# Moving every fourth read-out product of a selective scan from VectorE to GpSimd

## What was changed

GpSimd makes the read-out product of the units u with u % 4 == 2, 16 of the 64. Their rows of C go to DRAM beside the rows of B, and SyncE's queue broadcasts each back into one of two row buffers in SBUF. TensorE spreads the other 48 rows of C, and adds the products in an order in which a GpSimd unit's comes behind its successor's (0, 1, 3, 2, 4, 5, 7, 6, ...).

```diff
+POOL_EVERY, POOL_AT = 4, 2
+POOL_READS = SCAN_UNITS // POOL_EVERY
+def on_pool(u):
+    return u % POOL_EVERY == POOL_AT
+DVE_READS = [u for u in range(SCAN_UNITS) if not on_pool(u)]
+ADDS = [v for u in range(SCAN_UNITS) if not on_pool(u) for v in ((u, u - 1) if u and on_pool(u - 1) else (u,))]
+ADD_AT = {u: k + 1 for k, u in enumerate(ADDS)}
+READ_AT = {u: k + 1 for k, u in enumerate(DVE_READS)}
...
+        c_row = xi[:].rearrange("p k b n -> p (k b n)")[:, -2 * N:].rearrange("p (j n) -> p j n", n=N)
...
+            def c_row_of(m):
+                u = POOL_EVERY * m + POOL_AT
+                b, n = u // DS, u % DS
+                if m == 0:
+                    sp.wait_ge(conv_done, NH * B)
+                if m >= 2:
+                    sp.wait_ge(pool_read, m - 1)
+                sp.dma_start(c_row[:, m % 2], bc_d[DS + n, b * N:(b + 1) * N].partition_broadcast(P)
+                             ).then_inc(row_c_in[m % 2], 16)
...
-                sp.dma_start(b_d[:, b * N:(b + 1) * N], dbl[16:32, b * N:(b + 1) * N]).then_inc(b_out[b], 16)
+                sp.dma_start(bc_d[:, b * N:(b + 1) * N], dbl[16:48, b * N:(b + 1) * N]).then_inc(b_out[b], 16)
...
+            def pool_read_of(m):
+                u = POOL_EVERY * m + POOL_AT
+                pool.wait_ge(row_c_in[m % 2], 16 * (m // 2 + 1))
+                pool.wait_ge(scanned, u + 1)
+                if m:
+                    pool.wait_ge(y_added, ADD_AT[u - POOL_EVERY])
+                nc.gpsimd.tensor_tensor(read_out[:, u % 4, :].rearrange("p (k n) -> p k n", n=N),
+                                        state[:, u % 4, :].rearrange("p (k n) -> p k n", n=N),
+                                        c_row[:, m % 2:m % 2 + 1, :].to_broadcast([P, NH, N]),
+                                        ALU.mult).then_inc(pool_read, 1)
+            def drive_and_read(u):
+                drive_of(u)
+                if u >= 3 and on_pool(u - 3):
+                    pool_read_of((u - 3) // POOL_EVERY)
...
             for u in range(DS, SCAN_UNITS):
-                drive_of(u)
+                drive_and_read(u)
+            pool_read_of(POOL_READS - 1)
...
-                nc.scalar.copy(dbl[:, b * N:(b + 1) * N], ps[0:32, b, :]).then_inc(dbl_done, 1)
+                nc.scalar.copy(dbl[:, b * N:(b + 1) * N], ps[0:48, b, :]).then_inc(dbl_done, 1)
...
-                if u >= 4:
-                    dve.wait_ge(read_full, u - 3)
+                if u >= 4 and on_pool(u):
+                    dve.wait_ge(pool_read, u // POOL_EVERY)
+                elif u >= 4:
+                    dve.wait_ge(read_full, READ_AT[u - 4])
...
             for u in range(SCAN_UNITS):
                 scan_of(u)
-                if u:
+                if u and not on_pool(u - 1):
                     read_of(u - 1)
...
             def add_y(u):
-                pe.wait_ge(read_full, u + 1)
+                if on_pool(u):
+                    pe.wait_ge(pool_read, u // POOL_EVERY + 1)
+                else:
+                    pe.wait_ge(read_full, READ_AT[u])
...
-                if u % DS == DS - 1:
-                    pe.wait_ge(y_added, u + 1)
+                if ADD_AT[u] % DS == 0:
+                    pe.wait_ge(y_added, ADD_AT[u])
                     pe.sem_inc(y_full, 1)
...
-            for u in range(SCAN_UNITS):
+            for u in ADDS:
                 if u % DS == 0:
                     start_y(u // DS)
                 add_y(u)
-                if u + 2 < SCAN_UNITS:
-                    spread_c(u + 2)
+                if not on_pool(u) and READ_AT[u] + 1 < len(DVE_READS):
+                    spread_c(READ_AT[u] + 1)
```

More of the change, by code:

```diff
@@ L242, in tower_kernel @@
         dbl_mem = sb("dbl_mem", [P, 2, SPAN], F32, mam)
-        dbl = dbl_mem[0:32].rearrange("p k n -> p (k n)")
+        dbl = dbl_mem[0:48].rearrange("p k n -> p (k n)")
         c_stack = sb("c_stack", [P, T], BF16, mam)
@@ L321, in tower_kernel @@
         part_d = dram("part_d", [B, 2, 3, P, N], BF16)
-        b_d = dram("b_d", [DS, T])
+        bc_d = dram("bc_d", [2 * DS, T])
         route_d = dram("route_d", [T, ROUTE])
@@ L365, in tower_kernel @@
         row_b_in = [sem(f"row_b_in{j}") for j in range(ROW_PAIRS)]
+        row_c_in = [sem(f"row_c_in{j}") for j in range(2)]
+        pool_read = sem("pool_read")
         c_full = sem("c_full")
@@ L463, in rows_of @@
                     sp.wait_ge(b_out[b], 16)
-                sp.dma_start(b_row[:, k % ROW_PAIRS], b_d[n:n + 2, b * N:(b + 1) * N].partition_broadcast(P)
+                sp.dma_start(b_row[:, k % ROW_PAIRS], bc_d[n:n + 2, b * N:(b + 1) * N].partition_broadcast(P)
                              ).then_inc(row_b_in[k % ROW_PAIRS], 16)
+            def c_row_of(m):
[7 more added lines that the diff above has]
+                             ).then_inc(row_c_in[m % 2], 16)
             for b in range(B):
                 sp.wait_ge(dbl_done, b + 1)
-                sp.dma_start(b_d[:, b * N:(b + 1) * N], dbl[16:32, b * N:(b + 1) * N]).then_inc(b_out[b], 16)
+                sp.dma_start(bc_d[:, b * N:(b + 1) * N], dbl[16:48, b * N:(b + 1) * N]).then_inc(b_out[b], 16)
                 if b == 1:
@@ L472, in _ @@
                         rows_of(k)
+                    c_row_of(0)
             for k in range(ROW_PAIRS, SCAN_UNITS // 2):
                 rows_of(k)
+                if k % 2:
+                    c_row_of((k - 3) // 2)
+            c_row_of(POOL_READS - 1)
             sp.wait_ge(y_done, B)
@@ L1118, in read_of @@
             def read_of(u):
-                dve.wait_ge(c_full, u + 1)
+                j = READ_AT[u] - 1
+                dve.wait_ge(c_full, j + 1)
                 dve.wait_ge(scanned, u + 1)
                 if u >= 4:
-                    dve.wait_ge(y_added, u - 3)
+                    dve.wait_ge(y_added, ADD_AT[u - 4])
                 nc.vector.tensor_tensor(read_out[:, u % 4, :].rearrange("p (k n) -> p k n", n=N),
                                         state[:, u % 4, :].rearrange("p (k n) -> p k n", n=N),
-                                        ps[:, 6 + u % 2:7 + u % 2, :].to_broadcast([P, NH, N]),
+                                        ps[:, 6 + j % 2:7 + j % 2, :].to_broadcast([P, NH, N]),
                                         ALU.mult).then_inc(read_full, 1)
@@ L1474, in _, with spread_c @@
             pe.wait_ge(diag_done, 1)
-            def spread_c(u):
+            def spread_c(j):
+                u = DVE_READS[j]
                 b, n = u // DS, u % DS
-                if u >= 2:
-                    pe.wait_ge(read_full, u - 1)
-                if u == 0:
+                if j >= 2:
+                    pe.wait_ge(read_full, j - 1)
+                if j == 0:
                     pe.wait_ge(c_done, 4)
@@ L1487, in spread_c @@
                     pe.wait_ge(late_mid_done, 2 * (B - 2))
-                mm(ps[:, 6 + u % 2, :], pick_sb[:, n, :], c_stack[:, b * N:(b + 1) * N], start=True,
+                mm(ps[:, 6 + j % 2, :], pick_sb[:, n, :], c_stack[:, b * N:(b + 1) * N], start=True,
                    stop=True).then_inc(c_full, 1)
```

## The computation

```python
dt = softplus(dbl[..., :dt_rank] @ W_dt + b_dt)
A = -exp(A_log)
def step(h, inp):
    dt_t, B_t, C_t, x_t = inp
    dA = exp(dt_t[..., None] * A)
    h = h * dA + (dt_t * x_t)[..., None] * B_t[:, None, :]
    y_t = einsum('bds,bs->bd', h, C_t)          # the read-out
    return (h, y_t)
_, ys = lax.scan(step, h0, xs)
y = (swapaxes(ys, 0, 1) + xc * D) * silu(z)
out = einsum('bld,dm->blm', y, W_out)
```

## The kernel as it stood

| | before |
|---|---|
| median of three runs | 724.26 us |
| the profiled execution's own time | 724.99 us |
| its span | 723.2 us |
| DVE (VectorE) busy | 511.6 us, 71% |
| PE (TensorE matmul) busy | 467.5 us, 65% |
| POOL (GpSimd) busy | 282.5 us, 39% |
| ACT (ScalarE) busy | 269.5 us, 37% |
| mean granted TensorE clock | 0.831 |

### Its profile

How to read it: one execution, slowest core, us unless ns; L and a number is a source line. 1 busy time by engine, 2 the same in 40 slices (tenths; PEclk the granted TensorE clock), 3 DMA queues, 4 the chain that set the end, 5 groups by cost and what they waited for, 6 DMA issues and landing times. The chain is left out here.

```text
span 723.2 us, 5897 instructions
## 1 busy us (share of the span) xinstructions
PE 467.5 (65%) x1819; PEld 225.6 (31%) x1819; DVE 511.6 (71%) x904; ACT 269.5 (37%) x407; POOL 282.5 (39%) x208
## 2 busy tenths in 40 slices
PE   0413437988988574966667576766768378817990
PEld 0201102223333433322222222222225246616870
DVE  1861845887843567979999997999997747792430
ACT  0220304555655160788432233433330633411320
POOL 5730000100000405249685574766751720024872
PEclk9955755999999775858998788999999659955995
DMA  7143352130000001344333224233102940021234
GB/s 196 31 110 105 97 127 72 22 69 2 2 1 1 15 0 15 56 77 108 87 79 67 59 80 136 69 87 74 44 0 95 385 108 0 1 58 29 44 43 69
DMA packets 33989, 49.18 MB, mean 68 GB/s; under 512 B 9368, under 2 KB 21665, under 8 KB 32033
## 3 DMA queue, kind: packets, MB, share of 16 engines
q1 hardware_dynamic: 26870, 40.13, 20.5%
q0 software_dynamic: 4784, 7.22, 5.4%
q10 hardware_dynamic: 2306, 1.48, 0.7%
HBM read 41.03 MB, written 8.67 MB: 69 GB/s over the span
## 5 line engine op out<-in xcount | busy, mean ns | idle before, releaser
L586 POOL TENSOR_TENSOR drive<-dtx,b_row 128x1024 f32<-128x1024 f32 x64 | 150.5, 2357 | 76.0 <-DVE state L1114 66.2
L1503 PE MATMUL ps<-read_out,id_f 128*128 128x512 f32 x256 | 133.7, 647 | 69.1 <-DVE read_out L1124 69.1
L1114 DVE TENSOR_TENSOR_SCAN state<-ps,drive 128x1024 f32<-128x1024 f32 x64 | 145.9, 2280 | 5.3 <-ACT ps L786 5.3
L786 ACT ACTIVATE ps<-dt,a_neg 128x511 f32<-128x511 f32 x128 | 82.9, 681 | 132.6 <-DVE state L1114 123.6
L1023 DVE TENSOR_REDUCE nmax<-ps 128x1 f32<-128x512 f32 x128 | 82.8, 687 | 49.7 <-PE ps L1359 48.4
L1503 PEld LDWEIGHTS ps<-read_out,id_f 128*128 128x128 f32 x256 | 47.0, 200 | 147.4 <-DVE read_out L1124 111.0
L720 ACT ACTIVATE probs_mem<-ps 128x1024 f32<-128x1024 f32 x64 | 62.8, 1024 | 57.6 <-PE ps L1377 56.8
L1124 DVE TENSOR_TENSOR read_out<-state,ps 128x1024 f32<-128x1024 f32 x64 | 76.3, 1193 | 0.2 <-PE ps L1488 0.2
L1359 PE MATMUL ps<-k_stack,q_stack 99*128 99x512 bf16 x128 | 56.2, 451 | 27.9 <-DMA k_stack<-cb_row 14.3
L1377 PE MATMUL ps<-q_stack,k_stack 102*128 102x512 bf16 x128 | 41.1, 411 | 14.3 <-DMA q_stack<-nmax_row 14.1
L514 POOL TENSOR_SCALAR vare<-mv 128x4 f32<-128x4 f32 x20 | 4.9, 243 | 101.2 <-DVE mv L881 100.7
(11 more groups left out here) (260 smaller groups left out, 791.9 us busy)
## 6 DMA issues: line engine op xcount, KB each, us to landing
b_row<-b_d SPq DMA_DIRECT2D x32, 512.0 KB, 4.9
w_sb<-w SPq DMA_DIRECT2D x8, 1024.0 KB, 12.9
part_d<-qk_part SPq DMA_DIRECT2D x3, 768.0 KB, 6.7
probs_mem<-key_d SPq DMA_DIRECT2D x4, 512.0 KB, 6.5
q_stack<-part_d SPq DMA_DIRECT2D x3, 384.0 KB
k_stack<-part_d SPq DMA_DIRECT2D x3, 384.0 KB
odd_d<-zero_sb SPq DMA_DIRECT2D x1, 1024.0 KB, 5.2
route_d<-xn SPq DMA_DIRECT2D x1, 1024.0 KB, 5.3
```

The lines of the kernel that those rows point to most:

```text
L586: nc.gpsimd.tensor_tensor(drive[:, u % 4, :].rearrange("p (k n) -> p k n", n=N), dtx[:, :, b * N:(b + 1) * N], b_row[:, u // 2 % ROW_PAIRS ...
L786: ins = nc.scalar.activation(ps[:, 2 * (u % 2) + half, 1:], dt[:, half, b * N + 1:(b + 1) * N], ACT.Exp, scale=a_neg[:, half, n:n + 1])
L1114: nc.vector.tensor_tensor_scan(state[:, u % 4, :], ps[:, 2 * (u % 2):2 * (u % 2) + 2, :].rearrange("p k n -> p (k n)"), drive[:, u % 4, :] ...
L1503: ins = mm(ps[:, 4 + half, :], id_f[:], read_out[:, u % 4, half * N:(half + 1) * N], start=False, stop=True, skip_group_check=True)
```

## Measured

Faster: a run takes 0.53% less time than it did.

The changed kernel took 718.98 us (median of 18 runs, 715.64 to 722.58), the kernel before, in the same comparison, 723.85 us (18 runs, 717.99 to 726.53). The ratio is 0.9947, with a 95% interval of 0.9928 to 0.9966: faster, by 2.5 to 5.2 us. The predicted 711.7 us and its range (707.5 to 716.5) were missed; the kernel gained under half of what was forecast.

A forecast was written before the change was run, and what follows sets the result against it. The prediction took VectorE to bound the scan: 17.8 us saved, less 1.1 for a decay wait, 1.1 at the closing gate and 3 at sequence boundaries, gave 12.6 us and a time of 711.7 us, range 707.5 to 716.5.

The forecast's parts named there:

- VectorE bounds the scan, and 16 products of 1.11 us fewer save 17.8 us: Scan on VectorE: scan 2.20 us plus read-out product 1.11, no gap; removing 16 of 64 products saves 17.8 us.
- GpSimd, at 5 x 2.357 us for every 12.1 us, stays below VectorE: GpSimd beside the scan: five products take 11.8 us per four units, against VectorE's 12.1; nearly full, four buffers allow drift.
- The opposite outcome that had been named: GpSimd's state products beside scans taking 3.0 us, not 2.36: 80 need 240 us, kernel about 737 us; given little chance.
- At the three boundaries between sequences the late add makes the gate wait about 1 us more each, 3 us in sum, and at the end 1.1 us are not gained: Gates: late adds of units 14, 30, 46 cost 3 us; unit 62 added after 63 forfeits the last 1.1 us.
- A wait for a decay grows by 1.1 us: VectorE in the scan: one 3.8 us wait, where ScalarE issues DMAs at a fixed time, grows by 1.1 us.
- Nothing was put down for VectorE's preparation of dt and dtx inside the scan: VectorE's dt and dtx operations in the scan: the prediction's sum holds no term for them.

## Afterwards

### Why the prediction was wrong

The main cause: the change gave back 6.9 us of its gain in front of four instructions, the gate multiplications at the end of each sequence. Their waits grew from 3.4 to 10.3 us. TensorE had to add GpSimd's product of unit 14, 30, 46 or 62 behind the last read-out product of the sequence, although it had been ready for some 4 to 13 us, and the gate needs both adds. With the adds put back in the order of the units at these four places alone, and everything else as changed, the gates waited 3.4 us and the kernel took 711.43 us against 724.32 (ratio 0.9821, 0.9788 to 0.9855), where the change itself had 0.9947 (0.9928 to 0.9966), and 0.9917 (0.9879 to 0.9954) in a second comparison.

The forecast was a net gain of 12.6 us, and the terms read from the traces give 6.3. The 6.3 us that are missing are 2.8 in the waits of the gates, 2.4 in a cost that had been put at nothing, and 1.1 in the waits for decays. Together they make 718.0 us of the forecast of 711.7; none of the three alone would have carried it out of its range (707.5 to 716.5).

Point by point:

- *VectorE bounds the scan, and 16 products of 1.11 us fewer save 17.8 us.* Right. Scans and read-outs kept their durations (2275 and 1192 ns in the mean), 48 read-outs remained, and no scan waited for a drive or for a product of GpSimd.
- *GpSimd, at 5 x 2.357 us for every 12.1 us, stays below VectorE.* Right. Its product of a state took 2357 ns, what a drive took in the kernel before (the drives themselves took 2385 in the mean after the change), and GpSimd still sat idle for 42 us ahead of its 80 products. With its products cut to 8 of 512 columns the gates still waited 9.7 us. The opposite outcome that had been named, products of 3.0 us and 737 us in all, did not show in any trace.
- *At the three boundaries between sequences the late add makes the gate wait about 1 us more each, 3 us in sum, and at the end 1.1 us are not gained.* This is the step that failed most, by the size of its first term: 3 us were forecast for the boundaries, and 5.8 measured. The mechanism was named, but priced with adds of 1.98 us, TensorE's time at 2.4 GHz. The first boundary agreed (0.79 us of new wait). At the two others the wait was 3.27 and 2.40 us, where before it was 0.66 and nothing. There the add of the last read-out took 3.78 and 3.59 us; the granted clock was 0.50 (the 1.2 GHz level) and 0.66 in the 5 us around it, and TensorE had stood idle for 8.28 and 3.29 us before. At the third place the kernel before ran at 1.00, with read-outs at an even 3.31 us; after the change VectorE does two scans on end there, and TensorE, which takes the ready product of unit 46 only later, pauses. With all adds in the order of the units it adds that product in the pause, the clock was 1.00 and the last add took 1.99 us. At the second place the clock was 0.50 before too, but only one add stood in front of the gate. The end came out as forecast (2.75 us of wait before, 3.88 after). Together the two terms were 6.9 us instead of 4.1.
- *A wait for a decay grows by 1.1 us.* It happened twice, since there are two such places: the waits were 1.5 and 3.8 us before (5.3 in sum) and 2.60 and 4.87 after. The prediction had counted one. Each grew by about the 1.1 us of one read-out product. The forecast put the wait down to ScalarE issuing DMAs at a fixed time, and that time is not fixed: the scan that waited longest began 119.3 us behind the first scan before, and 115.4 us after.
- *Nothing was put down for VectorE's preparation of dt and dtx inside the scan* (the step sizes, and their products with x, for the two later sequences), and no reason was given. This step failed too, and cost 2.4 us: the four pairs of operations, two of them in the scan, took 12.4 us before and 14.8 after. GpSimd's fuller schedule brings it. The two operations, whose inputs both lie in SBUF, take 1.22 us where GpSimd is idle, and inside the scan they end about 1.1 us after the GpSimd instruction that was under way at their start.

The two groups in the changed kernel, 310 to 560 us:

```profile
L1143 DVE TENSOR_TENSOR dtx<-dt,xc 128x1024 f32<-128x1024 f32 x4 | 9.0, 2241 | 0.1
L1141 DVE TENSOR_TENSOR dt<-dt,dtx 128x1024 f32<-128x1024 f32 x4 | 5.8, 1444 | 1.6 <-ACT dt L826 1.6
```

and with GpSimd's products cut to 8 columns:

```profile
L1142 DVE TENSOR_TENSOR dt<-dt,dtx 128x1024 f32<-128x1024 f32 x4 | 7.8, 1947 | 1.6 <-ACT dt L827 1.6
...
L1144 DVE TENSOR_TENSOR dtx<-dt,xc 128x1024 f32<-128x1024 f32 x4 | 4.9, 1225 | 0.1
```

VectorE's timeline in the changed kernel shows how, against GpSimd's row of three products on end:

```profile
393.50 1.68 DVE L1141 TENSOR_TENSOR dt<-dt,dtx 128x1024 f32<-128x1024 f32 x1
395.21 3.26 DVE L1143 TENSOR_TENSOR dtx<-dt,xc 128x1024 f32<-128x1024 f32 x1
```

```profile
389.43 7.96 POOL L618 TENSOR_TENSOR drive<-dtx,b_row 128x1024 f32<-128x1024 f32 x3
```

GpSimd's three end at 397.39 and VectorE's second operation at 398.47. GpSimd was held up as well: the third of its three took 3.34 us, where 2.36 is usual. Before, GpSimd had one product under way there (392.00 to 394.36 us) and none behind it, so that only the first operation was held up:

```profile
392.89 2.55 DVE L1091 TENSOR_TENSOR dt<-dt,dtx 128x1024 f32<-128x1024 f32 x1
395.48 1.23 DVE L1093 TENSOR_TENSOR dtx<-dt,xc 128x1024 f32<-128x1024 f32 x1
```

The Trainium skill says of this (page "SBUF — State Buffer", section "SBUF: two separate sides") that VectorE and GpSimd share a pair of ports as an exclusive lock, which a VectorE instruction with two SBUF inputs contends for only against a GpSimd instruction that reads SBUF, and that the loser waits for the whole instruction. The traces agree: the second operation took 3.26 us against a GpSimd product and 1.22 without one, and with GpSimd's products cut to 8 columns the four pairs took 12.7 us again. The scans and the read-outs, which read one of their operands from PSUM, show no such wait (2275 and 1192 ns in the mean, 2280 and 1193 before).

The sum in the traces is -17.8 + 6.9 + 2.2 + 2.4 = -6.3 us, and the scan stage shrank by 6.6 us (233.5 to 226.9), by 5.8 us in a second trace of the changed kernel. The medians differ by 4.9 us and, in the second comparison, by 6.0. The traced execution of the changed kernel itself gained only 2.4 us; it reached the first scan 4.6 us late, and the second trace, with its first scan at 320.5 us, did not.

That the late add costs without GpSimd was shown in the kernel before: with all products on VectorE, the last two adds of each sequence swapped and the next row of C spread ahead of them, it took 735.68 us against 724.32 (ratio 1.0172), its gates waiting 13.6 us. In that run and in the change alike, the second add and slower matmuls came together (a granted clock of 0.73 at its first gate). How the 6.9 us divide between the two was not isolated; at the first boundary of the changed kernel, where the add took 1.98 us, the wait is 0.8 us. Nor was it isolated that the pause lowers the clock: the pause at that first boundary was 2.65 us, the one at the third 3.29.

### What to carry to other kernels

When a product is moved to another engine, look at where its consumer stands in the order of the engine that takes it up: an add that is harmless behind its successor in the middle of an accumulation becomes the last link at its end, and in this kernel four such adds ate 6.9 of 17.8 us, while the 12 others cost nothing that shows. For a term that hangs on TensorE after a pause, the longer duration that the same trace shows at 1.2 GHz belongs in the range as well (3.78 us here beside 1.98 us). And before a half-idle engine is filled, look for the few instructions of the bounding engine that have both inputs in SBUF: here they were the ones that felt it.

### What the runs showed of the hardware

In the changed kernel TensorE's granted clock was lower in places although its work in the scan was less. In the 5 us around the last read-out's add of the third sequence it was 0.66, where the kernel before had 1.00; TensorE had been idle for 3.29 us instead of 1.11, and the add took 3.59 us instead of 1.98. Elsewhere in this trace the adds at 367.38 and 473.45 us took 3.37 and 3.62 us after 3.51 and 3.29 us of idle time, and those at 355.27, 379.51 and 485.57 us took 1.98 us after 2.27, 2.65 and 2.64. The length of the pause alone does not settle it: with the last two adds of each sequence swapped in the kernel before, the two at the first gate took 5.13 us after 2.92 us, where 3.70 is their time at the upper level.

VectorE's operations with both inputs in SBUF and GpSimd's products held each other up. The former took 1.22 us alone and up to 3.26 us beside GpSimd. Of GpSimd's 64 drives two took 3.34 us, one at each of the two preparations of dt inside the scan, where the longest before the change had taken 2.38.

GpSimd's elementwise product of 128 x 1024 float32 took 2357 ns in the mean when its first operand was a state that VectorE had just written, the same as its drives, whose first operand is a fixed tile, in the kernel before, with VectorE scanning at its side in both.
